# Attention's row added on VectorE, the residual moved into the expert blocks, setup and expert splits reordered

### Which function is being tuned?

```python
def layernorm(x): return (x - mean(x)) / sqrt(var(x) + eps)

# x: (2, 1024, 256), ctx: (2, 64, 256)
q = layernorm(x) @ Wq.T + bq;  k = ctx @ Wk.T + bk;  v = ctx @ Wv.T + bv
x = x + tanh(g_xattn[0]) * (softmax(q @ k.T) @ v)

n = layernorm(x)                                   # hidden states of the experts
p, e = top_k(softmax(n @ gate_w), 2);  p = p / sum(p)
y = sum over the 2 chosen experts of p * ((silu(n @ w1[e]) * (n @ w3[e])) @ w2[e])
x = x + tanh(g_ffn[0]) * (y + n)

x = x + tanh(g_xattn[1]) * (layernorm(x) @ W1.T + mean(ctx) @ W2.T + b)
x = x + tanh(g_ffn[1]) * ffn(layernorm(x))         # 256 -> 1024 -> 1024 -> 1024 -> 256, ternary weights with scales
```

### What does the change do?

`own_rows` is gone. `attend` starts its own accumulation; VectorE adds each half of the result to `X` (`rows_added`), and reads `X` for the second statistics; ScalarE writes only `xb`, from `X`. `alpha` and `beta` are computed once on VectorE, which applies them to `X`, one tile at every second expert block from the tenth on (`residual`). Values are the turned `VT`, not products of their own. The copy of the folded keys goes from VectorE to ScalarE, two constants from GpSimd to VectorE. ScalarE's queue now issues the loads of the identity, the first rows, `cols` and `rows`, and expert loads stand earlier in SyncE's order. Splits stand in another order, and GpSimd's are released by `dve_ohr` and `dve_both`. Per-group LayerNorm tiles become per-tile slices, without their waits. Raw panels are loaded four blocks later, and small products that keep TensorE running stand in the group loop.

```diff
@@ -329,23 +330,25 @@
 
             weight(ctxTs[:, :, :], ctxT, dma_key)
             weight(WkT[:, :, :], wkT, dma_key)
-            eng.dma_start(colv[:, :], cols).then_inc(dma_key, 16)
-            rows_of(0)
             weight(Wq[:, :, :], wq, dma_q)
             weight(gw[:, :, :], gate, dma_q)
-            eng.dma_start(ident[:, :], identity).then_inc(dma_q, 16)
-            eng.dma_start(rowv[:, :], rows).then_inc(dma_v, 16)
+            for e in range(2):
+                load_expert(e)
+            weight(WvT[:, :, :], wvT, dma_v)
             rows_of(1)
-            weight(WvT[:, :, :], wvT, dma_v)
+            for e in range(2, NES):
+                load_expert(e)
             eng.dma_start(kc[:, :], consts).then_inc(dma_c, 16)
             for g in range(2, NG):
                 rows_of(g)
-            for e in range(NES):
+            for e in range(NES, 10):
                 load_expert(e)
             weight(W2T[:, :, :], w2T, dma_w)
             weight(W1s[:, :, :], w1T, dma_w)
+            for e in range(10, 12):
+                load_expert(e)
             for g in range(NG):
-                for e in range(NES + 3 * g, NES + 3 * g + 3):
+                for e in range(12 + 3 * g, min(E, 15 + 3 * g)):
                     load_expert(e)
 
                 eng.wait_ge(act_xb, TG * (g + 1))
@@ -365,8 +368,8 @@
                 if i >= 2:
                     eng.wait_ge(b_ye, i - 1)
                     eng.dma_start(ys_blocks(i - 2), yb[:, (i - 2) % 4, :]).then_inc(dma_ys[(i - 2) % 4], 16)
-                if i % 2 == 0 and i // 2 < NRAW:
-                    load_raw(eng, i // 2)
+                if i >= 4 and i % 2 == 0 and i // 2 - 2 < NRAW:
+                    load_raw(eng, i // 2 - 2)
 
 
...
             def factor1(g):
+                ts = slice(g * TG, (g + 1) * TG)
                 eng.wait_ge(ln_var[0], g + 1)
-                eng.tensor_tensor(rstd1[:, g * TG:(g + 1) * TG], veps1[:, :], mhalf[:, :], ALU.pow).then_inc(ln_rstd[0], 1)
+                eng.tensor_tensor(rstd1[:, ts], veps1[:, ts], mhalf[:, :], ALU.pow).then_inc(ln_rstd[0], 1)
 
             def factors2(g):
 
                 ts = slice(g * TG, (g + 1) * TG)
                 eng.wait_ge(ln_var[1], g + 1)
-                eng.tensor_tensor(rstd2[:, ts], veps2[:, :], mhalf[:, :], ALU.pow).then_inc(ln_rstd[1], 1)
-                eng.wait_ge(ln_rstd[1], 2 * g + 1)
-                eng.tensor_tensor(nmr2[:, ts], mean2[:, :], rstd2[:, ts], ALU.mult).then_inc(ln_rstd[1], 1)
-                own(eng.tensor_scalar(alpha[:, ts], rstd2[:, ts], tg[:, 2:3], 1.0, ALU.mult, ALU.add))
-                eng.wait_ge(ln_rstd[1], 2 * g + 2)
-                own(eng.tensor_scalar(beta[:, ts], nmr2[:, ts], tg[:, 2:3], None, ALU.mult))
-                own.done()
-                eng.tensor_scalar(nmr2[:, ts], nmr2[:, ts], 1.0, None, ALU.mult).then_inc(pool_fac, 1)
+                eng.tensor_tensor(rstd2[:, ts], veps2[:, ts], mhalf[:, :], ALU.pow).then_inc(ln_rstd[1], 1)
+                eng.wait_ge(ln_rstd[1], g + 1)
+                eng.tensor_tensor(nmr2[:, ts], mean2[:, ts], rstd2[:, ts], ALU.mult).then_inc(pool_fac, 1)
 
             factor1(0)
-            own(eng.memset(ones[:, :], 1.0))
-            own.done()
-            eng.memset(flagf[:, :], 0.0).then_inc(pool_const, 1)
 
             for s in (*f_act, *f_hl, f_w3r):
                 eng.sem_inc(s, 1)
@@ -452,14 +448,19 @@
                                       ALU.subtract).then_inc(pool_el, 1)
                 done[0] += n
 
+            split_low(2)
             for g in range(1, NG):
                 factor1(g)
                 split_low(1)
+            split_low(1)
             for g in range(NG):
-                if g == 0:
-                    eng.wait_ge(act_setup, ACT_TG)
+
+                if g > 0:
+                    eng.wait_ge(dve_ohr, g)
+                split_low(1)
+                eng.wait_ge(dve_both, g + 1)
+                split_low(2)
                 factors2(g)
-                split_low(4)
...
-                eng.tensor_scalar(veps1[:, :], mv1[:, :, 1], EPS, None, ALU.add).then_inc(ln_var[0], 1)
+                eng.tensor_scalar(veps1[:, g * TG:(g + 1) * TG], mv1[:, :, 1], EPS, None, ALU.add).then_inc(ln_var[0], 1)
+
+            def rows_added(g):
+
+                for q in range(2):
+                    half = slice(g * TG + 2 * q, g * TG + 2 * q + 2)
+                    eng.wait_ge(pe_o, 2 * g + q + 1)
+                    eng.tensor_tensor(X[:, half, :], bank[4 + 2 * (g % 2) + q][:, :].rearrange("p (t d) -> p t d", t=2),
+                                      X[:, half, :], ALU.add).then_inc(dve_x1, 1)
 
             def statistics2(g):
-
-                for j in range(TG):
-                    if j % 2 == 0:
-                        eng.wait_ge(pe_o, 2 * g + j // 2 + 1)
-                    own(eng.bn_stats(stats[:, j, :], bank[4 + 2 * (g % 2) + j // 2][:, (j % 2) * D:(j % 2 + 1) * D]))
+                ts = slice(g * TG, (g + 1) * TG)
+                for j in range(TG):
+                    eng.wait_ge(dve_x1, 2 * g + j // 2 + 1)
+                    own(eng.bn_stats(stats[:, j, :], tiles(g)(j)))
                 own.done()
                 for j in range(TG):
                     own(eng.bn_aggr(mv2[:, j, :], stats[:, j, :]))
                 own.done()
-                if g > 0:
-
-                    eng.wait_ge(pool_fac, g)
-                own(eng.tensor_scalar(mean2[:, :], mv2[:, :, 0], -1.0, None, ALU.mult))
-                own.done()
-                eng.tensor_scalar(veps2[:, :], mv2[:, :, 1], EPS, None, ALU.add).then_inc(ln_var[1], 1)
+                own(eng.tensor_scalar(mean2[:, ts], mv2[:, :, 0], -1.0, None, ALU.mult))
+                own.done()
+                eng.tensor_scalar(veps2[:, ts], mv2[:, :, 1], EPS, None, ALU.add).then_inc(ln_var[1], 1)
...
@@ -670,8 +672,11 @@
                             own(ins)
                 ins.then_inc(dve_ohr, 1)
 
+            own(eng.memset(ones[:, :], 1.0))
+            own(eng.memset(flagf[:, :], 0.0))
+            own.done()
             eng.memset(ones128[:, :], 1.0).then_inc(dve_setup, 1)
-            eng.wait_ge(dma_q, 16 * 3)
+            eng.wait_ge(dma_q, 16 * 2)
...
             statistics1(0)
-            eng.wait_ge(pe_setup, PE_QK)
-            eng.tensor_copy(QKx[:, :, :, 0:KEYS],
-                            bank[5][:, 0:DK * P].rearrange("p (k b n) -> p k b n", k=DK, b=NB)).then_inc(dve_setup, 1)
             own(eng.memset(onesE[:, :], 1.0))
             own(eng.memset(diff[:, :], 0.0))
             own(eng.memset(ones16[:, :], 1.0))
@@ -702,23 +704,22 @@
             own.done()
             eng.tensor_scalar(tri16[:, :], kc[:, K_TRI:K_TRI + P], 1.0, None, ALU.add).then_inc(dve_setup, 1)
             weights_normalised(0)
-            scores_shifted(1)
             statistics1(2)
             own(eng.reduce_sum(csum[:, :], ctxTs[:, :, :].rearrange("p k (b n) -> p (k b) n", b=NB), AX.X))
             own.done()
             eng.tensor_scalar(cmean[:, :, :], csum[:, :].unsqueeze(2).to_broadcast([P, DK * NB, P]), 1.0 / KEYS, None,
                               ALU.mult).then_inc(dve_setup, 1)
+            statistics1(3)
             for g in range(NG):
+                if g + 1 < NG:
+                    scores_shifted(g + 1)
                 two_largest(g)
+                rows_added(g)
                 statistics2(g)
                 rank_picked(g)
                 if g + 1 < NG:
                     weights_normalised(g + 1)
                 row_hot(g)
-                if g + 3 < NG:
-                    statistics1(g + 3)
-                if g + 2 < NG:
-                    scores_shifted(g + 2)
...
+            def residual(t):
+
+                if t == 0:
+                    eng.wait_ge(pool_fac, NG)
+                    eng.wait_ge(act_xb, NT)
+                    own(eng.tensor_scalar(alpha[:, :], rstd2[:, :], tg[:, 2:3], 1.0, ALU.mult, ALU.add))
+                    own(eng.tensor_scalar(beta[:, :], nmr2[:, :], tg[:, 2:3], None, ALU.mult))
+                    own.done()
+                own(eng.tensor_scalar(X[:, t, :], X[:, t, :], alpha[:, t:t + 1], beta[:, t:t + 1], ALU.mult, ALU.add))
 
...
                     context_weight(i // 2)
+                if i % 2 == 0 and 0 <= i // 2 - 5 < NT:
+                    residual(i // 2 - 5)
                 if i % 2 and 0 <= (i - 9) // 2 < DVE_PAN:
                     round_panel((i - 9) // 2)
...
                 if g >= 2 and k == 0:
 
-                    eng.wait_ge(pe_o, 2 * (g - 1))
+                    eng.wait_ge(pe_s, g - 1)
                 eng.activation(xT[:, g % 2, k, :], bank[g if k and g < 2 else 3][:, :], ACT.Copy).then_inc(act_xT, 1)
...
             def rows_normed(g):
-
                 eng.wait_ge(pool_fac, g + 1)
                 if g >= 2:
 
                     eng.wait_ge(dma_xb[g % 2], 16 * (g // 2))
                 for j in range(TG):
                     t = g * TG + j
```

(110 more changed lines are left out.)

1 line of the change is left out of this document (removed).

### Where does the old version spend its time?

The page is one execution under the profiler, slowest core; times in us unless marked ns, Lnnn a source line. Parts: engine busy times, 40 slices in busy tenths (PEclk is TensorE's granted clock), DMA queues, the critical chain, the costliest instruction groups (busy, mean ns, idle before and its releaser), DMA issues.

```text
span 565.4 us, 8223 instructions
## 1 busy us (share of the span) xinstructions
PE 514.6 (91%) x2900; PEld 441.9 (78%) x2900; DVE 324.3 (57%) x859; ACT 210.8 (37%) x465; POOL 156.9 (28%) x159
## 2 busy tenths in 40 slices
PE   7895748799998968999999999999999999999994
PEld 6773646789898856788889788889788889788883
DVE  3269669566655255687453687463777463744432
ACT  1234465367776822612113612113612112721110
POOL 0016666465563348511002411002511001000000
PEclk9686767899999988999999999999999999999997
DMA  8302333379979364213100413100413100222101
GB/s 246 146 1 85 121 122 121 112 225 333 323 242 129 107 212 168 74 38 93 38 1 19 132 36 95 37 2 6 144 23 106 40 0 2 75 57 74 39 1 42
DMA packets 33921, 54.63 MB, mean 97 GB/s; under 512 B 4081, under 2 KB 17905, under 8 KB 33874
## 3 DMA queue, kind: packets, MB, share of 16 engines
q1 hardware_dynamic: 30082, 43.67, 24.3%
q0 software_dynamic: 3792, 10.36, 7.6%
HBM read 43.66 MB, written 10.35 MB: 96 GB/s over the span
## 4 chain that ended last, share of the span: by engine, by line
PE 76%; DMA 8%; DVE 6%; POOL 3%; issue 3%; ACT 2%; SPq 0%; POOLq 0%; DVEq 0%
PE bank L1478 21%; PE bank L1477 21%; DMA xg<-xb_dram,perm 6%; PE bank L1443 5%; PE bank L1446 5%; PE bank L1509 3%; PE bank L1508 3%; PE bank L1140 2%; PE bank L1211 2%; PE bank L1147 2%; PE bank L1142 2%; PE bank L1141 2%; PE bank L1337 1%; DVE ohr L667 1%; PE bank L1232 1%
## 5 line engine op out<-in xcount | busy, mean ns | idle before, releaser
L1115 ACT ACTIVATE sg<-bank,colv 128x512 f32<-128x512 f32 x64 | 44.1, 689 | 188.6 <-PE bank L1478 188.6
L1477 PE MATMUL bank<-Ah,Wr 128*128 128x512 f32 x256 | 100.2, 391 | 0.0
L1477 PE MATMUL bank<-Bh,Wr 128*128 128x512 f32 x256 | 99.9, 390 | 0.0
L1478 PE MATMUL bank<-Al,Wr 128*128 128x512 f32 x256 | 99.8, 390 | 0.0
L1478 PE MATMUL bank<-Bl,Wr 128*128 128x512 f32 x256 | 99.8, 390 | 0.0
L1477 PEld LDWEIGHTS bank<-Ah,Wr 128*128 128x128 f32 x256 | 48.1, 188 | 11.0 <-DVE Al L900 0.8
L1478 PEld LDWEIGHTS bank<-Bl,Wr 128*128 128x128 f32 x256 | 48.1, 188 | 9.8
L1477 PEld LDWEIGHTS bank<-Bh,Wr 128*128 128x128 f32 x256 | 48.1, 188 | 9.8
L1478 PEld LDWEIGHTS bank<-Al,Wr 128*128 128x128 f32 x256 | 48.1, 188 | 9.7
L471 POOL DMA_INDIRECT xg<-xb_dram,perm x47 | 45.6, 970 | 34.4 <-PE bank L1337 27.7
L1443 PE MATMUL bank<-xTh,Wr 128*128 128x512 f32 x128 | 51.0, 398 | 0.0
(11 more groups left out here) (219 smaller groups left out, 1090.8 us busy)
## 6 DMA issues: line engine op xcount, KB each, us to landing
Wraw<-panels SPq DMA_DIRECT2D x22, 512.0 KB, 5.7
stage<-panels SPq DMA_DIRECT2D x44, 256.0 KB, 2.6
ES<-experts SPq DMA_DIRECT2D x16, 384.0 KB, 4.3
ys_dram<-yb SPq DMA_DIRECT2D x47, 128.0 KB, 4.5
X<-x SPq DMA_DIRECT2D x4, 512.0 KB, 5.6
xb_dram<-xb SPq DMA_DIRECT2D x4, 512.0 KB, 3.3
out<-outb SPq DMA_DIRECT2D x3, 512.0 KB, 3.3
xg<-xb_dram,perm POOLq DMA_INDIRECT x47, 5.2
```

The lines of the kernel that those rows point to most:

```text
L1115: eng.activation(sg[:, (8 * layer + m) % 3, :], bank[m % 4][:, :], ACT.Gelu, scale=colv[:, c + m:c + m + 1]).then_inc(f_act[m], 1)
L1477: mm(bank[m % 4][:, :], Wr[:, base:base + P], h[0][:, k, :], start=k == 0, stop=False)
L1478: ins = mm(bank[m % 4][:, :], Wr[:, base:base + P], h[1][:, k, :], start=False, stop=k == FK - 1 and not general)
```

### How long did it take before?

| | |
|---|---|
| median of 3 runs | 565.25 us (563.71 to 566.29) |
| the profiled execution | 567.18 us, its span 565.4 us |
| mean granted clock of TensorE | 0.944 |
| busy share: TensorE, weight loads | 91%, 78% |
| busy share: VectorE, ScalarE, GpSimd | 57%, 37%, 28% |
| chain that ended last: TensorE, DMA, VectorE | 76%, 8%, 6% |
| setup, to the first MAX8 of the routing | 0 to 37.3 us |
| the four groups and the end of routing | 37.3 to 111.4 us |
| expert blocks | 111.4 to about 190 us |
| last layer | to 565.4 us |

### Did it help?

Faster: a run takes 4.0% less time than it did.

| | before | after |
|---|---|---|
| median | 565.77 us (563.71 to 568.47, 4 runs) | 542.81 us (542.32 to 546.12, 4 runs) |
| ratio to before, 95% interval | | 0.9604 (0.9548 to 0.9660) |
| span of the profiled execution | 565.4 us | 540.4 us |
| mean granted clock | 0.944 | 0.966 |

By the ratio the kernel is 3.96% faster, 22.4 us of 565.8 (the medians differ by 23.0, the two profiled spans by 25.0). The span splits at four points that can be read in every timeline: the start of the first MAX8 (the routing of the first group), the end of the last `row_hot`, TensorE's first transposes of gathered rows, and its first transposes of `X` behind the expert blocks.

What follows compares the result with a forecast made beforehand. The prediction held that, once the ring over shared PSUM banks opened, VectorE would pace the group loop. It summed 565.25 - 7 (setup) - 7.5 (loop) + 1 (expert blocks) to about 551.5 us, said 551, range 543 to 560.

Steps and rivals of the forecast that it cites:

- setup -7: Setup: with TensorE's row copy, wide value products and a constant wait gone, the first MAX8 starts about 7 us earlier.
- loop -7.5: Group loop: the ring opens, VectorE sets the pace at 51.7 us nearly fully occupied, so about 7.5 us are won.
- expert blocks +1: Expert blocks: residual mostly hidden; the first panel, rounded on VectorE at the ninth block, may cost a microsecond.
- the copy of the rows (3.08 us): Setup: TensorE's copy of the rows, 3.08 us ahead of the first MAX8, goes.
- wide products of the values (2): Setup: the values' 256-wide products and their bias products become narrow transposes, about 2 us less.
- a wait for a constant (1.69): Setup: the wait of 1.69 us for GpSimd's constant goes.
- The 1.3 us charged for scores shifted ahead of MAX8: Setup: scores shifted ahead of MAX8 cost about 1.3 us, set against the savings there.
- The one more shift of scores, 1.3 us: Group loop: one more shift adds 1.3 us to VectorE's work.
- the fault of the shared banks: Between groups: TensorE's copy waits 7.34 and 5.33 us for ScalarE's last X rows because both share PSUM banks.
- keeping GpSimd off VectorE's slow stretches: Group loop: splits released at chosen points are worth a little more, taken back by clock products and ScalarE's burst.
- the burst of five high splits: ScalarE: holds up exponentials, eating the gain ahead of the experts; with residual unhidden, about 572 us; chance of slower 0.04.
- The late first panel: Expert blocks: first panel loaded four blocks later and rounded on VectorE at the ninth, which may cost a microsecond.

### Why was the prediction right in direction and half right in its reasons?

**The outcome.** 551 us was forecast, in a range of 543 to 560, and 542.8 us measured, a hair below its lower end: -22.4 us instead of -14. The sum was setup -7, loop -7.5, expert blocks +1 (its terms make 551.75, not 551.5). The two profiles, whose spans differ by 25.0 us, have -13.3, -10.3 and +1.7, and -3.2 for the end of routing, which had no term. All terms of the gain came out larger than forecast, so nothing cancelled; the right direction does not confirm the reasons given for it.

**The setup, mis-sized by half.** It was priced by what leaves TensorE's path: the copy of the rows (3.08 us), wide products of the values (2), a wait for a constant (1.69). The wait was the head of a longer chain, and that was missed: the constant fed the gate's tanh, and ScalarE copied the first columns out only behind that tanh, so the first scores came about 3 us late; and TensorE, idle there, then ran at a lower granted clock. With only this chain put back, the first MAX8 came 5.2 us later and the kernel took 8.7 us more. The copy of the rows, priced highest at 3.08 us, takes 1.95 us of TensorE's time in the setup at full clock; in the three kernels that had it put back there the first MAX8 came 0 to 1.8 us later, where a microsecond is scatter between profiles. The 1.3 us charged for scores shifted ahead of MAX8 were no new cost, as they stood there before, while 2 us of statistics that moved into the setup had no term. The other 7 us of the setup's gain (loads issued from two queues, values by transposes, softmax weights ahead of the second scores) were not taken apart.

**The clock.** It was only named, as something that the small products might cost. Before, the clock in the stretch ahead of the first MAX8 was 0.82, and 0.68 in the loop; after, 1.00 and 0.79. Without the small products in the loop its clock was 0.52 and the kernel took 4.2 us more, so they give back more than they take. The Trainium skill (TensorE: Matmul & The Clock Gate, What's actually happening) says that the throttled state is the default and that activity releases it; the trace agrees: 16 score products took 3.18 us behind idle time and 1.98 us behind work.

**The loop: right that VectorE would set the pace, wrong about what had kept it from doing so.** The prediction said that VectorE would be busy nearly throughout a loop of 51.7 us. It is busy 46.11 of 48.70 us. The added rows were priced well (1.28 us a group, where 1.5 had been forecast), and so were the statistics. Two things in the sum were wrong. The one more shift of scores, 1.3 us, does not exist: the shifts of two groups lie in the loop in both kernels, and two ahead of the first MAX8. And operations of VectorE held up beside GpSimd's splits cost about 3 us less than before (an estimate from their durations), where the prediction let this gain cancel. But the credit went to the move of the row's addition off TensorE, and this falls: with TensorE's copy, ScalarE's two outputs and the banks as before, the loop took 49.0 us and the kernel 545.0 us. Nor was it the place of the copy in TensorE's order: behind the rank products in the kernel before, it gave 0.5% (563.3 us) and 3.1 us of the loop, and ahead of them in the changed one, with the row's addition on TensorE, the loop still took 49.0 us (546.5 us in all).

**The main cause of the loop's gain is the order of the expert splits on ScalarE and GpSimd.** With that order alone put back, over the copy in its old place, the loop grew from 49.0 to 60.5 us, past the 59.1 of the kernel before, and the kernel from 546.5 to 558.1 us. The old order put four splits between the factors of one group and the next, and ScalarE's half of them behind columns that TensorE could only make behind its copy, which waited for X rows made with those factors. With it TensorE's clock in the loop fell from 0.97 to 0.75, which made the copies longer, and splits fell beside `row_hot`; how the 11.5 us of the loop divide among these was read from one timeline and not tested. The new order also takes six of ScalarE's 16 splits out of the loop, into the setup; this share was not measured apart. With the old order VectorE waited 9.7 us for rank products behind all this; in the kernel before it was 10.8 us, and the loop's gain is 10.3 us. The prediction had taken TensorE's waits of 7.34 and 5.33 us at the copy for the fault of the shared banks, which was to stop one step too early: the releaser of the X rows was GpSimd's factors, and what held those up was the splits (for the first group also statistics of the fourth; with these moved away VectorE's idle time in the loop stayed at 12.7 us). It then gave the reordered splits only the credit of keeping GpSimd off VectorE's slow stretches, and let that cancel against the burst of five high splits, which it also named as the strongest way to lose; the VectorE of the changed kernel has one wait in the loop, 0.73 us, and it is not for ScalarE's exponentials. The old order without the copy was not run, nor the new order in the kernel before, so how much of the gain the one takes without the other stays open.

**GpSimd beside VectorE.** Releasing GpSimd's splits by VectorE's progress keeps them off `row_hot`: one of its operations lasted up to 1843 ns before and 315 ns at most after, and 1892 ns with the two waits taken out. The Trainium skill (SBUF — State Buffer, SBUF: two separate sides) calls the port pair that these two engines share an exclusive lock: of two instructions that need it, the one that starts first has it for its whole length, and the other waits. The trace agrees, an operation of 0.3 us lasts as long as a split of 1.8 us. The worth of the two waits, though, was 1.6 us in the medians with overlapping intervals. Without them VectorE was busy 47.29 us in the loop, with them 46.11, as for the most part one held-up operation was swapped for another.

**The end of routing, no term in the sum.** It took 14.6 us and takes 11.4. A scan of 16 elements took 1.75 us beside a GpSimd split and takes 0.19 us now that the splits are done earlier, so that the permutation is out 4.8 us behind the last `row_hot` instead of 6.7. The other 1.3 us, between the permutation and the first gathered block, were not taken apart. With the chain of the constant put back TensorE was still at slow products there, and VectorE waited 5.87 us.

**The expert blocks, as forecast within the scatter.** The 16 residual operations took 0.405 us each, 6.5 us of VectorE, and are hidden: the blocks took 89.6 us with them, and 87.9, 89.7 and 90.9 us in three kernels that had the row's addition back on TensorE and no residual there. So the +1.7 us cannot be told from the differences between profiles. The late first panel was not tested.

### What carries over to other kernels?

When an engine waits at an instruction, follow the releaser back until a work item appears that the chain does not need, here the weight splits in GpSimd's and ScalarE's queues, and move that; taking away the instruction at which the wait shows may gain nothing. Compare busy and idle time of the pacing engine apart: equal busy time and 10 us less idle time say at once that the gain is waiting. Then look into the busy time too, since here 5.1 us of new work hid in an unchanged sum. In this kernel background work was cheap where the queue's next urgent item did not have its input yet, and a gap of a few microseconds on TensorE is priced with the slower products behind it.

### What did the runs show that was not expected?

- A delay of 3.05 us in the first scores grew to 5.2 us at the first MAX8, 14.5 us at the first expert block of the profiled execution, and 8.7 us in the medians, with the granted clock at 0.84, 0.64 and 0.69 in the setup from 7.9 us on, the loop and the end of routing (1.00, 0.79 and 1.00 in the changed kernel).
- 28 small products of 128x128 in the loop raised its granted clock from 0.52 to 0.79 and took 4.2 us off the kernel.
- Moving 2 us of statistics from the loop into the setup put the first MAX8 5.0 us later, through one small tile shared by the groups and GpSimd's place in its queue.
- Without the added rows VectorE was as busy in the loop (45.86 us) as with them (46.11), since more of its operations were held up beside splits on GpSimd.
